# Preparation of the next image dealt out over the sampling tiles of this one

**Profile.** The page is one execution under the profiler, slowest core; times in us unless marked ns, Lnnn a source line. Parts: engine busy times, 40 slices in busy tenths (PEclk is TensorE's granted clock), DMA queues, the critical chain, the costliest instruction groups (busy, mean ns, idle before and its releaser), DMA issues.

```text
span 4725.6 us, 101881 instructions
## 1 busy us (share of the span) xinstructions
PE 4066.3 (86%) x35185; PEld 3295.2 (70%) x35185; DVE 3060.6 (65%) x5870; ACT 2350.1 (50%) x4360; POOL 20.2 (0%) x92
## 2 busy tenths in 40 slices
PE   3899878998789987899878998699986998869988
PEld 2699646995469954699537985389853898539975
DVE  6776567765677647675576755767557775577746
ACT  1555435554455543554535545355443554446544
POOL 0000000000000000000000000000000000000000
PEclk8899878998789977899878998799987998879988
DMA  3122031220322203222032210222102221122210
GB/s 114 55 80 80 1 108 60 79 76 1 108 66 79 69 0 108 69 79 67 5 104 75 80 60 15 93 82 79 53 32 89 77 79 46 46 77 81 80 40 36
DMA packets 283063, 310.48 MB, mean 66 GB/s; under 512 B 18510, under 2 KB 249294, under 8 KB 282510
## 3 DMA queue, kind: packets, MB, share of 16 engines
q1 hardware_dynamic: 282794, 307.10, 20.2%
HBM read 239.54 MB, written 67.50 MB: 65 GB/s over the span
## 4 chain that ended last, share of the span: by engine, by line
PE 74%; DVE 13%; issue 6%; ACT 6%; DMA 1%; SPq 1%; DVEq 0%; ACTq 0%; POOL 0%; POOLq 0%
PE bank L1189 32%; PE bank L1179 16%; PE bank L1300 7%; PE bank L1128 5%; PE bank L1154 3%; PE bank L1162 2%; PE bank L1139 2%; PE bank L1317 2%; DVE x L838 2%; PE bank L1274 2%; DVE work L833 2%; ACT work L1037 2%; DVE stats L542 1%; ACT work L1043 1%; DVE work L825 1%
## 5 line engine op out<-in xcount | busy, mean ns | idle before, releaser
L1189 PE MATMUL bank<-arena_x,wt 128*128 128x256 f16 x11520 | 1688.5, 272 | 9.1 <-DVE x L687 8.5
L1189 PEld LDWEIGHTS bank<-arena_x,wt 128*128 128x128 f16 x11520 | 1110.3, 97 | 120.3 <-DVE x L687 13.0
L1179 PE MATMUL bank<-work 128*128 128x180 f16 (+1 forms) x9216 | 1009.6, 248 | 39.7 <-DVE work L616 17.5
L909 ACT ACTIVATE arena_x<-bank 128x360 f16<-128x360 f32 (+1 forms) x1536 | 749.2, 489 | 548.3 <-PE bank L1179 514.1
L1179 PEld LDWEIGHTS bank<-work 128*128 128x128 f16 x9216 | 793.7, 98 | 69.9 <-DVE arena_x L626 28.0
L1189 PE MATMUL bank<-work,wt 128*128 128x256 f16 x2304 | 627.5, 272 | 0.0
L626 DVE TENSOR_TENSOR work<-bank,arena_x 128x360 f16<-128x360 f32 (+1 forms) x768 | 425.4, 555 | 260.8 <-ACT arena_x L909 252.5
L892 ACT ACTIVATE work<-bank,small 128x512 f32<-128x512 f32 (+1 forms) x640 | 410.7, 642 | 363.0 <-PE bank L1154 363.0
L608 DVE SCALAR_TENSOR_TENSOR work<-work,bank 128x512 f32<-128x512 f32 (+1 forms) x640 | 403.4, 630 | 265.8 <-ACT work L892 265.2
L626 DVE TENSOR_TENSOR arena_x<-bank,arena_x 128x360 f16<-128x360 f32 (+1 forms) x768 | 425.3, 555 | 187.3 <-ACT arena_x L909 179.0
L900 ACT ACTIVATE work<-work 128x512 f16<-128x512 f32 (+1 forms) x640 | 375.7, 587 | 249.3 <-DVE work L608 234.4
(11 more groups left out here) (166 smaller groups left out, 3879.2 us busy)
## 6 DMA issues: line engine op xcount, KB each, us to landing
work<-xt_scratch SPq DMA_DIRECT2D x1536, 128.0 KB
x<-in_x_dram SPq DMA_DIRECT2D x64, 512.0 KB, 4.4
xt_scratch<-work SPq DMA_DIRECT2D x128, 256.0 KB, 2.2
out_dram<-x SPq DMA_DIRECT2D x64, 512.0 KB, 3.1
x<-in_L_conv_w_conv_dram SPq DMA_DIRECT2D x1, 2304.0 KB, 10.0
pick_y<-in_pick_y_dram SPq DMA_DIRECT2D x1, 576.0 KB
work<-in_L_conv_w_qkv_dram SPq DMA_DIRECT2D x1, 384.0 KB, 6.0
xt_scratch<-vhat SPq DMA_DIRECT2D x2, 192.0 KB, 3.2
```

Of the source, the lines that this page charges most:

```text
L909: nc.scalar.activation(hi, src, ACT.Copy).then_inc(s("s_hi"), 1)
L1179: ins = mm(dst, xt[:, u, t, a * C + h * P:a * C + (h + 1) * P], src, start=h == 0 and (a, b) == (0, 0), stop=(a, b) == PASSES[-1], skip_gr ...
L1189: ins = mm(bank[BANK_O][:, oh * MP:(oh + 1) * MP].rearrange("p (u n) -> p u n", u=MB), wt[:, k * NH + half, a, oh * P:(oh + 1) * P], S[par ...
```

**Old kernel.**

- time, median of 3 (lowest to highest): 4722.96 us (4718.95 to 4731.78)
- the profiled execution: its own time, its span: 4727.93 us, 4725.6 us
- mean granted TensorE clock: 0.891
- PE busy: 4066.3 us (86%)
- DVE busy: 3060.6 us (65%)
- ACT busy: 2350.1 us (50%)
- chain that ended last: PE 74%, DVE 13%, issue 6%, ACT 6%

**Computes.**

```python
def _forward(x, w_off, b_off, w_conv):          # layer 0, x is _gn(x)
    out = conv_general_dilated(x, w_off, (1, 1), ((1, 1), (1, 1))) + b_off[None, :, None, None]
    o1, o2, m = jnp.split(out, 3, axis=1)
    ...
    py, px = ys + dy, xs + dx                   # 9 sampling points per pixel
    sampled = jax.vmap(jax.vmap(_sample_group))(xg, py, px)      # bilinear
    y = (sampled * sigmoid(m)).reshape(b, C * KK, H, W)
    return jnp.einsum('bkhw,ok->bohw', y, w_conv)
...
x = x + _L0_conv_ref(_gn(x), ...)
x = x + _L1_conv_ref(_gn(x), ...)               # linear attention over all pixels
```

**Modification.** The front stage is cut into small steps. For the first image it runs alone (`ALONE`); for image i+1 its steps are dealt out over the 192 tiles of image i's sampling stage (`INLINE`: statistics at tiles 3, 9, ..., 45; chunk c has its steps 0 to 13 at tiles 54 + 16c to 67 + 16c). On TensorE a step stands ahead of the sampling matmuls of its tile; on ScalarE and VectorE it stands behind the tile's own work. The coefficients of the next image's first macro-tile are made in the last macro-tile of this one, and its first pixels are read then. x is read from DRAM again for this, into two small buffers `xs`, once for the statistics and once, with a row of overlap on each side, for the normalisation. The scratch has room for all images. The banks and buffers of the coefficients (`BANK_HX`, `BANK_HY`, `t_abs`, `a_full`) become single, which frees two banks for the front steps. The loop over pairs of macro-tiles is unrolled, and the program holds the front steps once more in the branch for far offsets.

```diff
+Plan = namedtuple("Plan", "stats gap at space")
+INLINE, ALONE = Plan(3, 6, 54, 16), Plan(0, 1, 14, 7)
+LAST_STEP = 13
...
-    BANK_HX, BANK_HY, BANK_S, BANK_O = (0, 1), (2, 3), (4, 5, 6), 7
+    BANK_HX, BANK_HY, BANK_S, BANK_O = 0, 1, (2, 3, 4), 5
+    BANK_F0, BANK_F1 = 6, 7
...
+    def chunk_steps(plan, g):
+        return [(c, g - plan.at - plan.space * c) for c in range(NC) if 0 <= g - plan.at - plan.space * c <= LAST_STEP]
...
 # VectorE
+        def front(n, g, plan):
+            c = statistics_at(plan, g)
+            if c is not None:
+                statistics(n, c)
+            if g == plan.at - 6:
+                dve.wait_ge(s("st_done"), (n + 1) * NC)
+                gn_sums(0, gd[0], n)
+            if g == plan.at - 4:
+                gn_variance(0, gd[0], n, bank[BANK_F1][:, 0:4])
+            if g == plan.at - 2:
+                gn_scale(0, gd[0], n)
+            for c, k in chunk_steps(plan, g):
+                if k == 0:
+                    normalize(n, c)
+                if k in (2, 3):
+                    low_part(n, c, k - 2)
+                if k == 7:
+                    transposed(n, c)
+                if k >= 9:
+                    offset_step(n, c, k)
...
                     sampled_low(near * (NM * NJ) + g, par, j)
+                    if not last:
+                        front(i + 1, g, INLINE)
...
 # TensorE
+        def transposes(n, c, t):
+            if t == 0:
+                pe.wait_ge(s("xn_lo"), (n * NC + c + 1) * NH)
+                pe.wait_ge(s("r_act"), n * NC + c + OPEN)
+                pe.wait_ge(s("r_read"), n * NC + c + OPEN)
+            else:
+                pe.wait_ge(s("xt_copied0"), n * NC + c + 1)
...
+        def spread_out(n, c):
+            pe.wait_ge(s("off_copied"), n * NC + c + 1)
+            pe.wait_ge(s("xt_copied1"), n * NC + c + 1)
...
+        def front(n, g, plan):
...
+            for c, k in chunk_steps(plan, g):
+                if k == 4:
+                    transposes(n, c, 0)
+                if k == 5:
+                    offsets(n, c, 0, 3)
+                if k == 6:
+                    transposes(n, c, 1)
+                    offsets(n, c, 3, 5)
+                if k == 8:
+                    spread_out(n, c)
...
+        def coefficients(q, m, f):
+            pe.wait_ge(s("hx_read"), q + 2)
...
+            pe.wait_ge(s("a_full"), q + 2)
...
+            def macro(m):
                 cut = [0, 0] + [10 * n for n in range(1, 10)] + [99, 108]
                 for j in range(NJ):
-                    f = j // 2
-                    if j % 2 == 0 and f < NF and not last:
-                        coefficients((Gm + 1) * NF + f, m + 1, 1 - par, f)
-                    sample(Gm * NJ + j, Gm, par, j)
-                    if not first:
+                    f, g = j // 2, m * NJ + j
+                    if j % 2 == 0 and f < NF and (m + 1 < NM or not last):
+                        if m + 1 == NM and j == 0:
+                            pe.wait_ge(s("r_done"), (i + 1) * NC + 1 + OPEN)
+                        coefficients(group_of(near, i, m + 1) + f, (m + 1) % NM, f)
+                    if not last:
+                        if g == 2 * NJ:
+                            pe.wait_ge(s("y_ready"), i * NC + OPEN)
+                        front(i + 1, g, INLINE)
+                    sample(near * (NM * NJ) + g, m, j)
+                    if m >= 1:
...
-            with pe.Else():
-                for f in range(NF):
-                    coefficients(near * (NM * NF) + f, 0, 0, f)
-                macro(0, 0, True, False)
-                with pe.Fori(0, NM // 2 - 1) as pair:
-                    macro(2 * pair + 1, 1, False, False)
-                    macro(2 * pair + 2, 0, False, False)
-                macro(NM - 1, 1, False, True)
+            with pe.Else():
+                for m in range(NM):
+                    macro(m)
```

More of the change, by code:

```diff
@@ L196, in deform_attention @@
     c2 = sb("c2", [P, 8, 16], f32)
-    work = sb("work", [P, 12032], f32)
+    work = sb("work", [P, 29696], f32)
     def carve(at, n, dt):
@@ L211, in deform_attention @@
+    t_abs = carve(11776, 512, f32)
+    a_full = carve(12288, 512, f32)
     NSB = NH * MB * KK * RP
[L212 to L237, removed]
+    S = [[carve(12800 + 2304 * (2 * n + s), NSB, f16).rearrange("p (h u k n) -> p h u k n", h=NH, u=MB, k=KK)
+          for s in range(2)] for n in range(2)]
@@ new lines, in deform_attention @@
+    xs = [carve(22016 + NH * XW * n, NH * XW, f32).rearrange("p (h n) -> p h n", h=NH) for n in range(2)]
+    xp = [carve(24576 + NH * XW * n, 2 * NH * XW, f16).rearrange("p (s h n) -> p s h n", s=2, h=NH) for n in range(2)]
+    stage = [carve(27136 + 512 * n, 1024, f16) for n in range(2)]
+    r_hat, r_sig, r_d = (carve(28160 + CH * n, CH, f32) for n in range(3))
+    far_py, far_px, far_m, far_hx, far_t, far_a = (carve(9472 + GK * P * n, GK * P, f32) for n in range(6))
+    far_hl = [carve(9472 + 6 * GK * P + GK * P // 2 * n, GK * P, f16) for n in range(2)]
@@ new lines, in deform_attention @@
+    kv = carve(9472, NB * (2 * HID + 1), f32).rearrange("p (t e) -> p t e", e=2 * HID + 1)
+    q_soft = carve(17696, HW, f32)
+    an = [carve(at, 1024, f32).rearrange("p (h n) -> p h n", h=NH) for at in (21792, 22816, 25888)]
+    sq = [carve(23840 + 1024 * n, 1024, f32).rearrange("p (h n) -> p h n", h=NH) for n in range(2)]
+    qs = [carve(25888 + 512 * n, 512, f32) for n in range(2)]
+    qe = [carve(26912 + 512 * n, 512, f32) for n in range(2)]
+    ek = [carve(25888 + 512 * n, 512, f32) for n in range(2)]
@@ L239, in deform_attention @@
+    ekx = [carve(26912 + 512 * n, 512, f32) for n in range(2)]
+    odiag = [carve(26912 + 512 * n, 512, f32) for n in range(2)]
+    kmx = carve(27936, 512, f32)
+    kmb = carve(28448, 128, f32)
+    kred = carve(28576, 128, f32)
+    kdiag = carve(28704, 128, f32)
+    ctxn = carve(28832, 128, f32)
+    ctxt = carve(28960, 128, f32)
+    m2 = carve(29088, 256, f32)
+    ekm = carve(29344, 8, f32)
+    ekmt = carve(29352, 128, f32)
     wc_raw = x[:, :, :].rearrange("p h n -> p (h n)")[:, 0:NH * KK * C].rearrange("p (h n) -> p h n", h=NH)
-    wc_hl = [arena_x[:, 4608 // 2 * s:4608 // 2 * (s + 1)].bitcast(f16).rearrange("p (h n) -> p h n", h=NH)
-             for s in range(2)]
+    wc_hl = [carve(9472 + 2304 * n, 4608, f16).rearrange("p (h n) -> p h n", h=NH) for n in range(2)]
@@ L290, in which_path, with front_end, statistics_at, group_of @@
         return flag > 0, *(eng.snap(reg, min_val=0, max_val=ni) for reg in counts)
+    def chunk_steps(plan, g):
+        return [(c, g - plan.at - plan.space * c) for c in range(NC) if 0 <= g - plan.at - plan.space * c <= LAST_STEP]
+    def front_end(plan):
+        return plan.at + plan.space * (NC - 1) + LAST_STEP
+    def statistics_at(plan, g):
+        n, r = divmod(g - plan.stats, plan.gap)
+        return n if r == 0 and 0 <= n < NC else None
+    def group_of(near, i, m):
+        return near * ((NM - 1) * NF) + (i + 1) * NF + (m - 1) * NF
+    def tiles_of(near, i, m):
+        return near * (NM - 1) + i + m
     @block.sync
@@ L328, in load, with rows @@
                          ).then_inc(s(f"x_in{c}"), 16)
+        def front(n, g, plan):
+            def rows(a, b):
+                return dram["x_v"][n].rearrange("h p n -> p h n")[:, :, a * W:b * W]
+            for c in range(NC):
+                if g == (0 if c < 2 else plan.stats + plan.gap * (c - 2) + 1):
+                    if c >= 2:
+                        sp.wait_ge(s("st_done"), n * NC + c - 1)
+                    sp.dma_start(xs[c % 2][:, :, 0:CH], rows(c * RC, (c + 1) * RC)).then_inc(s(f"xs_in{c % 2}"), 16)
+            for c in range(NC):
+                if g == (plan.stats + plan.gap * (NC - 2 + c) + 1 if c < 2 else plan.at + plan.space * (c - 2) + 4):
+                    if c < 2:
+                        sp.wait_ge(s("st_done"), n * NC + NC - 1 + c)
+                    else:
+                        sp.wait_ge(s("xn_lo"), (n * NC + c - 1) * NH)
+                    a, b = max(0, c * RC - 1), min(H, (c + 1) * RC + 1)
+                    at = a - (c * RC - 1)
+                    sp.dma_start(xs[c % 2][:, :, at * W:(at + b - a) * W], rows(a, b)).then_inc(s(f"xs_in{c % 2}"), 16)
+            for c, k in chunk_steps(plan, g):
+                for t in range(2):
+                    if k == 6 + 2 * t:
+                        sp.wait_ge(s(f"xt_copied{t}"), n * NC + c + 1)
+                        dst = xtd[ds(n * XR + (R + RC * c + 4 * t), 4), :, :]
+                        sp.dma_start(dst.rearrange("(m a) w c -> (a w) m c", a=2),
+                                     stage[t].rearrange("p (m c) -> p m c", m=2)).then_inc(s(f"xt_out{t}"), 16)
@@ new lines, in source_tiles, with scratch_written, front_alone @@
+        def source_tiles(i, m, u):
+            for t in range(NT):
+                src = xtd[ds(i * XR + (2 * PR * m + PR * u), QR), FROM[t]:FROM[t] + QC, :]
```

(178 more changed lines are left out.)

421 lines of the change are left out of this document (180 added, 241 removed).

**Outcome.** Change in run time: +0.88%.

| | before | after |
|---|---|---|
| time, median (lowest to highest) | 4724.26 us (4718.95 to 4731.78) | 4767.68 us (4759.0 to 4772.04) |
| span of the profiled execution | 4725.6 us | 4757.2 us |
| mean granted TensorE clock | 0.891 | 0.918 |

The ratio is 1.0088, with a 95% interval of 1.0068 to 1.0109: the changed kernel is 43 us slower. A gain of some 230 us was forecast.

The account below looks back on a forecast made before the run. Sampling was taken as bound by TensorE; 101 - 52 - 15 = 34 us an image, times seven 238, less perhaps 10 on the first image, gives 4723 - 228, about 4495 us. Predicted 4490 us, 8 in 10 between 4390 and 4600.

Parts of the forecast that it names:

- gained at a boundary: Front stage between images: its 105.9 us chain leaves the path except 4.9 us, about 101 us at each of seven boundaries.
- TensorE's work in a stage: Front work moved into the sampling stage: 42 us for eight chunks, about 8 of transposes, some 2 of coefficients, together 52 us.
- stalls and what comes with them, in a stage: Sampling stage: TensorE's steps wait for VectorE and ScalarE work behind the preceding tile, 1 to 3 us a chunk, about 15 an image.
- lost on the first image: First image, prepared alone in chunks one behind another: loses perhaps 10 us.
- slower case: Sampling stage: TensorE waits for a late VectorE at every step, stalls reach 60 us an image, about 4810 us; slower given 0.06.

**Why the prediction was wrong.**

The prediction gave 101 us gained at each of seven boundaries, 52 us of TensorE work and 15 us of stalls paid back in each sampling stage, 10 us lost on the first image: 4490 us. The kernel took 4767.68 us against 4724.26.

**The main cause.** The sampling stage takes back as much as the boundary gives (boundary: from an image's last weight matmuls to the next image's first; sampling stage: from there to that image's last). The seven boundaries became 94.8 us shorter in the mean, and the seven sampling stages with front work 92.1 us longer (in the third image 91.2 shorter and 94.3 longer, from 294.16 to 388.45). Of the 92.1 us 54.8 are TensorE's own front work in a stage where it had 1 us of idle time, 26.5 come from where the change places that work in the tile, and 10.8 are waits that remain with the best of three places tried, behind the tile's weight matmuls. With no net gain in a steady image (582.2 us before and 581.2 after, mean of six periods from one image's last weight matmuls to the next's), what is left is the first image, which pays and gets nothing.

The terms of the prediction against the profiled executions, in us:

| term | forecast | measured | off, over the kernel |
|---|---|---|---|
| gained at a boundary (seven) | 101 | 94.8 | 43 |
| TensorE's work in a stage (seven) | 52 | 54.8 | 20 |
| stalls and what comes with them, in a stage (seven) | 15 | 37.3 | 156 |
| lost on the first image | 10 | 51.6 | 42 |

The four add up to 261 us, from 228 gained to 33 lost.

**The gain at the boundary: nearly right.** Forecast 101 us, measured 90.8 to 96.6 us at six boundaries and 104.6 at the last, behind which no image is prepared. So the missing part goes with the preparation of the next image, or with the last image's program, which is a copy of its own behind the loop. The last boundary is 11.5 us shorter than the third image's (184.14 and 195.62 us), and two waits of TensorE make up nearly all of it. One is idle time of 10.0 us ahead of the first coefficients, 4.0 at the last boundary; the profile names nothing that it waited for, and its cause stays open. The other is 5.6 us: VectorE's first statistics of the next image stand in the first macro-tile, and the read they need is issued behind the last output and reload of this image. With the statistics three tiles later that wait was 1.0 us and six boundaries were 3.9 us shorter, but the stages were 2.2 us longer, and the kernel was only 9 us faster than the changed one, within the spread of the runs.

**TensorE's work: right.** Forecast 52 us a stage, at full clock. With TensorE's step moved behind the tile's weight matmuls, the stage ran at a granted clock of 1.00, and TensorE was busy 347.84 us against 293.02 before: 54.8 us more. That this is paid in full was shown apart: with two thirds of the offset convolution left out inside the stage, worked out as 125 us, the kernel took 4642.59 us, 125 us less by the medians and 114 by the profiled executions, and the waits did not change. In a stage with no idle time, work is not hidden but bought at its full price; the rest of the gain can only come from what the boundary wasted beyond that work.

**The stalls: the step that failed.** The change puts TensorE's front step of a tile ahead of the tile's sampling matmuls. The prediction named the cause, TensorE's steps waiting for work that VectorE and ScalarE do behind the preceding tile, and gave it 1 to 3 us a chunk, 15 us an image. It summed idle time only, and too little of it. Measured were 37.3 us an image in the mean: 29.3 us more idle time than before, 3.7 us a chunk, and 7 to 10 us more busy time, about half of it from stretches at half clock. After a wait of 2.47 us ahead of the transposes in the third image's stage the granted clock was 0.50, and ten weight matmuls took 2.33 us instead of 1.25. The share of the place was shown by two runs with the same instructions: with TensorE's step behind the sampling matmuls the kernel took 4665.91 us, with it behind the weight matmuls as well 4573.43 us, 194 us less than as changed and 3.2% less than before. That is 28.8 us in the third image's stage: 18.7 of idle time, 10.1 of busy time. In that last place the stages grew by 65.6 us in the mean, where 52 + 15 = 67 were forecast: the sum fits the change with TensorE's steps at the end of the tile, and not the change as it was made. The 4573.43 us lie in the stated range; the 83 us above 4490 are in the main the boundary's and the first image's shares.

Why ahead of the sampling matmuls is the worst of the three places, as far as the trace tells: TensorE's instructions stand in program order, so a step that waits for VectorE's work on the preceding tile holds back the sampling matmuls behind it, and it asks for that work before the tile's own sampling matmuls (some 0.5 us) and 10 weight matmuls (1.09 us) have passed. VectorE has a mean idle share that would do (272.8 us busy in 388.5), but at the end of a macro-tile its residual and statistics fall between a chunk's normalisation and its low part, and it is about 2 us behind just then. Mean idle time told nothing of this. Whether another order of VectorE's work, with TensorE's left alone, would have done as much was not tried. The prediction saw the risk and put 60 us of stalls in its slower case; the measured 37.3 us lie between its two cases. TensorE's steps had not been laid against VectorE's, tile by tile.

**The first image: mis-sized.** Forecast 10 us lost, found 51.6: its first weight matmuls start at 239.36 us instead of 187.81. From the first transpose to the last spreading the front stage took 61.6 us before, with TensorE busy for 59.5 of them, and now takes 103.3 us, with TensorE busy for 68.5 at a lower granted clock (0.80 against 0.88). Done chunk by chunk with single buffers and banks, TensorE's transposes wait for VectorE's low part in every chunk. This was read from the two traces and not tried apart. The profiled executions add up: 142.9 us later at the end of the first image's sampling (51.6 at its start, 91.4 in it), 5.8 us regained over the next six images and 104.3 over the last, whose boundary is shorter and whose stage carries no front work: 32.8 us later at the end of the last sampling stage.

The single coefficient buffers cost nothing where no chunk steps stand: such a macro-tile takes 19.76 us as before. TensorE's waits ahead of coefficient matmuls, 2.7 us in the third image's stage, were not tried apart.

**What to carry to other kernels.**

Work that is moved off a serial stretch into a stage where the same engine is full is paid there at full price; count on the difference between the stretch's length and that engine's busy time in it, not on the length. Place an in-order engine's added step where what it waits for is surely done, behind the engine's own independent work of that tile and not ahead of it: here that was worth 194 us with not one instruction fewer. And look at the other engine's load tile by tile, at the step that asks for it, since a mean idle share hides a backlog of two microseconds. A loop that runs over images also has a first and a last one: count what each of them pays and gets.

**What the runs showed of the hardware.**

Waits of 2.4 to 2.9 us in a stage where TensorE is otherwise busy (357.98 of 388.45 us) went with a granted clock of 0.50 in 17 of 28 cases, each for about 3 us, one for about 7. The same wait of 2.47 us, at the same step, brought 0.50 in the third image's stage and left 1.00 in the second's. A chunk of the third stage with 4.0 us of idle time in pieces of at most 1.1 us (33.39 us busy in 37.42) ran at 1.00. With most of the waits gone the third stage ran at 1.00 throughout.
